# Three of eight node blocks of the first pass turned into split form, with VectorE adding up their column sums

### Which function is being tuned?

```python
h = relu(layernorm(x))
x = x + (adj.T @ h) / adj.sum(axis=0)[:, None]        # message: column sums of adj; inf becomes 0
h = relu(layernorm(x))
x = x + relu(D1 (adj + I) D1 h W1)                    # D1 = (row sums + 1 + 1e-8) ** -0.5
h = relu(layernorm(x))
x = x + relu(D2 (adj + I) D2 (h W2.T + b))
u = relu(layernorm(x))
for _ in range(3):
    v = mlp_uv(adj @ u)                               # three layers each, leaky relu
    u = mlp_vu(adj @ v)
x = x + v
```

### Which lines change?

In pass 0, from the second superchunk on, the first three (SPLIT) of the eight node blocks are computed in split form. One fp32r product covers all three, 384 columns, with features on partitions (`split_acc`), from h_hi, h_lo, hi and lo. The other five stay f32 matmuls. What comes with it:

- TensorE: per piece five f32 blocks and three fp32r matmuls of 384 columns, behind waits for ScalarE (`row_summed`) and VectorE (`sub_ready`). At slot 2 of the next superchunk `sum_split`: three f32 matmuls of one column on the summed pieces, and three transposes.
- VectorE: per piece `add_and_split`, an add of 384 columns to a running sum of the pieces (`piece_sum`) and a subtraction of 384 columns into lo. In superchunk 0 the low halves of the starting operand (`start_lo`). `invert_col_sums` is at slot 6 for both halves. One more memset.
- ScalarE: the high halves of the starting operand (`start_hi`) in superchunk 0, and at slot 3 a copy of 384 columns out of PSUM (`copy_split`). hi's buffers are reused only after TensorE is through with the piece (`pieces_used`).
- SP: kept loads move. Pass 0 makes four, behind k = 7, 15, 23, 31 of superchunk 0; twelve are made in pass 1, one every nine pieces from k = 4 of the first superchunk, each behind a wait for the end of pass 0.

```diff
 def first_pass(s):
...
-                    if n % 10 == 9 and n // 10 - 1 in range(H0_AT):
-                        load_kept(n // 10 - 1)
+                    if s == 0 and k in KEPT:
+                        load_kept(KEPT.index(k))
...
                 for k in range(KT):
+                    if p == 1 and (s * KT + k) % 9 == 4 and len(KEPT) + (s * KT + k) // 9 < SC * len(KEPT):
+                        eng.wait_ge(pieces_used, FIRST)
+                        load_kept(len(KEPT) + (s * KT + k) // 9)
                     if k in KEPT:
-                        if p == 1 and s == 0:
-                            eng.wait_ge(pieces_used, FIRST)
-                            for at in range(H0_AT + KEPT.index(k), SC * len(KEPT), len(KEPT)):
-                                load_kept(at)
                         continue
...
+            def copy_split(h, G, s):
+                if h == 1 or s == 0:
+                    return
+                eng.wait_ge(pieces_used, (G + 1) * PER)
+                eng.activation(cols[:, 0, 0:SPLIT, :].rearrange("p q f -> p (q f)"), split_acc(s), ACT.Copy)\
+                   .then_inc(split_copied, 1)
...
+                def add_and_split(k):
+                    n = G * PER + k
+                    piece = ring[:, n % RING, 0:SPLIT_COLS]
+                    eng.wait_ge(row_summed, n + 1)
+                    if k == 0:
+                        eng.tensor_scalar(piece_sum(s), piece, 1.0, None, ALU.mult).then_inc(piece_added, 1)
+                    else:
+                        eng.wait_ge(piece_added, n - KT)
+                        eng.tensor_tensor(piece_sum(s), piece_sum(s), piece, ALU.add).then_inc(piece_added, 1)
+                    if n >= KT + LO:
+                        eng.wait_ge(pieces_used, n - LO + 1)
+                    eng.tensor_tensor(lo[:, k % LO, 0:SPLIT_COLS], piece, hi[:, k % HI, 0:SPLIT_COLS].bitcast(F32),
+                                      ALU.subtract).then_inc(sub_ready, 1)
...
-                    for j in range(2 * TH):
-                        op = eng.matmul(nodes(s % 2, j), ring[:, n % RING, j * P:(j + 1) * P], h0[:, k, :],
-                                        start=k == 0 and j % 2 == 0, stop=k == KT - 1, skip_group_check=True)
+                    first, last = k == 0, k == KT - 1
+                    for j in range(SPLIT if s > 0 else 0, 2 * TH):
+                        op = eng.matmul(nodes(s, j), ring[:, n % RING, j * P:(j + 1) * P], h0[:, k, :],
+                                        start=first and (j % 2 == 0 or s > 0 and j == SPLIT), stop=last,
+                                        skip_group_check=True)
+                    if s > 0:
+                        if first and s == 1:
+                            eng.wait_ge(h_ready, HALVES)
+                        eng.wait_ge(row_summed, n + 1)
+                        eng.matmul(split_acc(s), b[:, k, :], hi[:, k % HI, 0:SPLIT_COLS], start=first, stop=False,
+                                   skip_group_check=True)
+                        eng.matmul(split_acc(s), a[:, k, :], hi[:, k % HI, 0:SPLIT_COLS], start=False, stop=False,
+                                   skip_group_check=True)
+                        eng.wait_ge(sub_ready, n - KT + 1)
+                        op = eng.matmul(split_acc(s), a[:, k, :], lo[:, k % LO, 0:SPLIT_COLS], start=False, stop=last,
+                                        skip_group_check=True)
...
+            def sum_split(h, G, s):
+                if h == 1 or s == 0:
+                    return
+                eng.wait_ge(piece_added, s * KT)
+                for q in range(SPLIT):
+                    eng.matmul(split_sum(s, q), piece_sum(s)[:, q * P:(q + 1) * P], ones[:, :], start=True, stop=True,
+                               skip_group_check=True)
+                eng.wait_ge(split_copied, s)
+                for q in range(SPLIT):
+                    op = eng.transpose(split_turned(s, q), cols[:, 0, q, :], ident[:, :])
+                op.then_inc(split_summed, 1)
```

More of the change, by code:

```diff
@@ L32 @@
 FIRST = SC * KT
+SPLIT = 3
+SPLIT_COLS = SPLIT * P
 LN_EPS = 1e-5
@@ L81, in build @@
         minus_half = sb("minus_half", [P, 2 * TH])
+        ones = sb("ones", [P, 1])
         inv_raw = sb("inv_raw", [P, 2, TH])
@@ L98, in acc, with nodes, node_sums, split_acc @@
             return ps[:, bass.ds((parity * 2 + h) * BANK + a, b - a)]
-        def nodes(parity, j, a=0, b=P + 1):
-            at = parity * 4 * BANK + j * NODE
+        def nodes(s, j, a=0, b=P + 1):
+            at = s % 2 * 4 * BANK + (BANK if s > 0 and j == SPLIT else j * NODE)
             return ps[:, at + a:at + b]
-        def node_sums(parity, h):
-            at = parity * 4 * BANK + h * TH * NODE
+        def node_sums(s, h):
+            at = s % 2 * 4 * BANK + h * TH * NODE
+            if h == 0 and s > 0:
+                return nodes(s, SPLIT, P, P + TH)
             return ps[:, at:at + TH * NODE].rearrange("p (q f) -> p q f", f=NODE)[:, :, P]
+        def split_acc(s):
+            at = s % 2 * 4 * BANK
+            return ps[:, at:at + SPLIT_COLS]
+        def split_turned(s, q):
+            at = s % 2 * 4 * BANK
+            return ps[:, at + SPLIT_COLS:at + BANK] if q == SPLIT - 1 else nodes(s, SPLIT, NODE + q * P, NODE + (q + 1) * P)
+        def split_sum(s, q):
+            return nodes(s, SPLIT, P + 1 + q, P + 2 + q)
+        def block_sum(s, h, q):
+            return (q + 1) % TH if h == 0 and s > 0 else q
         def tail(h, q=None):
@@ L124, in build @@
         consts_made = sem("consts_made")
+        sub_ready = sem("sub_ready")
+        piece_added = sem("piece_added")
+        split_copied = sem("split_copied")
+        split_summed = sem("split_summed")
         mw_split = sem("mw_split")
@@ L363, in sum_rows @@
                     eng.wait_ge(ring_landed[n % RING], 16 * (n // RING + 1))
-                    if n >= HI:
+                    if n >= KT + HI:
+                        eng.wait_ge(pieces_used, n - HI + 1)
+                    elif n >= HI:
                         eng.wait_ge(row_summed, n - HI + 1)
@@ L489, in _ @@
                 "start0": joined({max(j * TH - 2, 0): [lambda j=j: normed_hi(j, 0)] for j in range(HALVES)},
-                                 {KT - 1: [split_weights_hi]}),
-                "message": lambda G, s: {},
-                "message_end": lambda G, s: slots([(16, 23, weighted_hi)], G, s),
+                                 joined({j * TH + 1: [lambda j=j: start_hi(j)] for j in range(HALVES)},
+                                        {KT - 1: [split_weights_hi]})),
+                "message": lambda G, s: slots([(3, 3, copy_split)], G, s),
+                "message_end": lambda G, s: slots([(3, 3, copy_split), (16, 23, weighted_hi)], G, s),
                 "conv1": conv(d_inv1, (19, 28, scale_hw(False))),
@@ L511, in _ @@
             eng.memset(h0[:, :, P:P + 1], 1.0).then_inc(consts_made, 1)
+            eng.memset(ones[:, :], 1.0).then_inc(consts_made, 1)
             eng.memset(minus_half[:, :], -0.5).then_inc(consts_made, 1)
@@ L538, in norm_rows, with split_lo, start_lo @@
                 op.then_inc(normed[h], 1)
-            def split_lo(j, count, src, relu=False):
+            def split_lo(j, count, src):
                 eng.wait_ge(h_hi_ready, count + j + 1)
                 part = slice(j * TH, (j + 1) * TH)
-                eng.scalar_tensor_tensor(out=h_lo[:, part, :], in0=src, scalar=0.0 if relu else 1.0,
-                                         in1=h_hi[:, part, :].bitcast(F32), op0=ALU.max if relu else ALU.mult,
-                                         op1=ALU.subtract).then_inc(h_ready, 1)
+                eng.tensor_tensor(h_lo[:, part, :], src, h_hi[:, part, :].bitcast(F32), ALU.subtract)\
+                   .then_inc(h_ready, 1)
+            def start_lo(j):
+                split_lo(j, 0, h0[:, j * TH:(j + 1) * TH, 0:P])
             def start0_stats(j):
@@ L566, in start_steps @@
                         steps.setdefault(slot, []).append(lambda j=j, step=step: step(j))
+                for j in range(HALVES):
+                    steps.setdefault(j * TH + 3, []).append(lambda j=j: start_lo(j))
                 return steps
@@ L589, in bulk @@
                     eng.wait_ge(hi_ready, n - FIRST + 1)
-                    if n >= FIRST + LO:
-                        eng.wait_ge(pieces_used, n - LO + 1)
+                    eng.wait_ge(pieces_used, n - LO + 1)
                     eng.tensor_tensor(lo[:, k % LO, :], piece_source(k, s, G), hi[:, k % HI, :].bitcast(F32),
                                       ALU.subtract).then_inc(lo_ready, 1)
-                run(None if p == 0 else bulk, steps)
+                run(bulk if p > 0 else add_and_split if s > 0 else None, steps)
             def invert_col_sums(h, G, s):
                 eng.wait_ge(pieces_used, (G + 1) * PER)
-                eng.reciprocal(inv_raw[:, h, :], node_sums(s % 2, h)).then_inc(inv_step[h], 1)
+                if h == 0 and s > 0:
```

(8 more changed lines are left out.)

22 lines of the change are left out of this document (12 added, 10 removed).

### What did one profiled run look like?

One profiled execution on the slowest core, in us unless ns is written; L12 is line 12 of the kernel. 1 busy time (PEld: TensorE's weight loads), 2 busy tenths in 40 slices (PEclk: granted clock), 3 DMA queues, 4 the chain that ended last, 5 costly groups with the idle time before them and its releaser, 6 DMA issues.

```text
span 1597.2 us, 23042 instructions
## 1 busy us (share of the span) xinstructions
PE 1580.4 (99%) x8268; PEld 1347.5 (84%) x8268; DVE 1267.0 (79%) x1584; ACT 1282.3 (80%) x1605; POOL 130.8 (8%) x117
## 2 busy tenths in 40 slices
PE   7999999999999999999999999999999999999998
PEld 7999996888788887888888888888888888888886
DVE  4202139999999999988988889988898888988986
ACT  6666687788887787788888788888788888888885
POOL 2200121211412203000000000000000000000000
PEclk9999999999999999999999999999999999999999
DMA  9999999998888998989999889898989998989995
GB/s 333 346 326 323 321 319 353 321 321 306 269 308 303 319 307 300 315 304 315 303 310 306 301 301 317 309 305 302 303 303 316 307 308 303 304 302 314 327 325 169
DMA packets 142675, 492.85 MB, mean 309 GB/s; under 512 B 15441, under 2 KB 23633, under 8 KB 142561
## 3 DMA queue, kind: packets, MB, share of 16 engines
q1 hardware_dynamic: 134160, 486.86, 88.7%
q10 hardware_dynamic: 7920, 3.93, 0.8%
q0 software_dynamic: 480, 0.59, 0.1%
HBM read 489.23 MB, written 2.10 MB: 308 GB/s over the span
## 4 chain that ended last, share of the span: by engine, by line
PE 80%; DVE 3%; issue 1%; DMA 1%; POOL 0%; ACT 0%; DVEq 0%
PE ps L869 24%; PE ps L856 24%; PE ps L859 24%; PE ps L941 2%; DVE lo L593 2%; PE ps L924 1%; PE ps L923 1%; PE ps L922 1%; DMA ring<-in_adj_t 1%; POOL ring L799 0%; PE ps L906 0%; PE ps L885 0%; PE ps L899 0%; PE ps L892 0%; DVE rows L536 0%
## 5 line engine op out<-in xcount | busy, mean ns | idle before, releaser
L593 DVE TENSOR_TENSOR lo<-ring,hi 128x1024 fp32r<-128x1024 f32 x784 | 950.2, 1227 | 124.2 <-ACT hi L383 88.2
L383 ACT ACTIVATE hi<-ring 128x1024 fp32r<-128x1024 f32 x784 | 824.3, 1060 | 207.2 <-PE ps L869 176.5
L856 PE MATMUL ps<-hi,h_lo 128*128 128x512 f32 x1792 | 560.3, 394 | 0.3 <-ACT hi L383 0.3
L869 PE MATMUL ps<-lo,h_hi 128*128 128x512 f32 x1792 | 554.9, 391 | 2.5 <-DVE lo L593 1.8
L859 PE MATMUL ps<-hi,h_hi 128*128 128x512 f32 x1792 | 552.6, 390 | 0.0
L869 PEld LDWEIGHTS ps<-lo,h_hi 128*128 128x128 f32 x1792 | 334.0, 188 | 78.8 <-DVE lo L593 10.5
L859 PEld LDWEIGHTS ps<-hi,h_hi 128*128 128x128 f32 x1792 | 336.4, 188 | 70.9
L856 PEld LDWEIGHTS ps<-hi,h_lo 128*128 128x128 f32 x1792 | 330.1, 188 | 64.2 <-ACT hi L383 0.7
L837 PE MATMUL ps<-kept,ring 128*128 128x129 f32 x2048 | 230.3, 276 | 9.0 <-ACT kept L331 9.0
L837 PEld LDWEIGHTS ps<-kept,ring 128*128 128x128 f32 x2048 | 230.2, 193 | 9.0 <-issue 9.0
L366 ACT ACTIVATE hi<-ring 128x1024 fp32r<-128x1024 f32 x128 | 134.9, 1054 | 67.8 <-DMA ring<-in_adj 63.9
(11 more groups left out here) (78 smaller groups left out, 566.2 us busy)
## 6 DMA issues: line engine op xcount, KB each, us to landing
ring<-in_adj_t SPq DMA_DIRECT2D x784, 512.0 KB, 4.9
ring<-in_adj SPq DMA_DIRECT2D x128, 512.0 KB, 5.2
kept<-in_adj_t SPq DMA_DIRECT2D x16, 512.0 KB, 6.8
out<-xs ACTq DMA_DIRECT2D x8, 256.0 KB, 5.0
xs<-in_x ACTq DMA_DIRECT2D x7, 256.0 KB, 6.9
xs<-in_x SPq DMA_DIRECT2D x1, 256.0 KB, 3.7
mw<-in_L_gnn_uv_W POOLq DMA_DIRECT2D x3, 64.0 KB, 5.1
h_next<-in_L_gnn_vu_W POOLq DMA_DIRECT2D x2, 64.0 KB, 5.3
```

Of the source, the lines that this page charges most:

```text
L383: eng.activation(hi[:, k % HI, :], piece_source(k, s, G), ACT.Copy).then_inc(hi_ready, 1)
L593: eng.tensor_tensor(lo[:, k % LO, :], piece_source(k, s, G), hi[:, k % HI, :].bitcast(F32), ALU.subtract).then_inc(lo_ready, 1)
L856: eng.matmul(acc(s % 2, h), b[:, k, :], hi[:, k % HI, h * BANK:(h + 1) * BANK], start=first, stop=False)
L869: op = eng.matmul(acc(s % 2, h), a[:, k, :], lo[:, k % LO, h * BANK:(h + 1) * BANK], start=False, stop=last)
```

### What were the times without the change?

| | us |
|---|---|
| median of 3 runs | 1599.11 (1598.60 to 1599.48) |
| the profiled execution | 1599.15 |
| its span, first to last instruction | 1597.2 |
| TensorE busy | 1580.4 |
| VectorE busy | 1267.0 |
| ScalarE busy | 1282.3 |

### What happened to the run time?

The kernel now needs 0.63% less time.

The changed kernel takes 1589.13 us (median of 4 runs, 1588.79 to 1589.71), the kernel before 1598.90 in the same session; the ratio is 0.9937, 95% interval 0.9925 to 0.9949. So 9.8 us are gone where 6.6 were forecast.

The account below looks back on a forecast made before the run. TensorE, busy 1580.4 of 1597.2 us, was taken as the bound. The terms -15.1+2.0+2.0+4.0+0.5 = -6.6 us, against a median of 1599.11, gave 1592.5 us; range 1587 to 1598, the forecast's own 1589.5 to 1596.

Parts of the forecast that it names:

- The matmuls: TensorE, superchunks 1 to 3 of pass 0: a piece takes 1.630 us, 0.157 less; 96 pieces save 15.1 us.
- The third rival: TensorE in pass 0: a 384-column fp32r matmul costs 0.227 us like a 512-column one, total 1607 us; chance 0.07.
- The closing step: TensorE after each split superchunk: three one-column f32 matmuls and three transposes, 1.0 us, twice in pass 0: 2.0 us lost.
- VectorE in superchunk 3: Pass 0, superchunk 3: VectorE's work in the middle slots exceeds its lead, 2.0 us lost (0.5 to 5).
- VectorE's lead: Pass 0, superchunk 3: VectorE runs 3.8 us ahead of TensorE's use, less some 0.7 for waits in rings: 3.1.
- the need of the middle: Pass 0, superchunk 3, slots 6 to 20: VectorE needs 28.7 us against TensorE's 24.5.
- waits at the h_lo splits: VectorE, superchunk 3 of pass 0: 0.9 us added for waits that are all in the shadow before the change.
- The second rival: VectorE bounds superchunk 3 of pass 0, operations at 0.55 us without overlap: 3 us more, 1595.5 us; chance 0.16.
- The start of pass 1: First superchunk of pass 1: a kept load ahead of ring load 4 delays piece 4, 4.0 us lost (1 to 6).
- The rest of pass 1: Pass 1 after its start: a kept load every 9 steps may make pieces late behind GpSimd's adds, 0.5 us (0 to 3).

Follow-up runs that it names:

- The third operation: Changed kernel plus an unread 128-column subtraction per piece on VectorE, in superchunk 3 (1591.15 us) or, in another kernel, in superchunk 1 (1589.53 us); single runs.
- both edits: Changed kernel with GpSimd's last degree power behind three identity adds of pass 1 and kept loads from k = 7 instead of 4: 1586.78 us, ratio 0.9922.

### Why was the prediction right, term by term?

**The matmuls.** Forecast -15.1 us, measured 96 x (1.787-1.640) = -14.1. The mechanism was right, the 384-column matmul at 0.174 instead of 0.171. The third rival (no cheaper than 512 columns) is refuted, and switching between the two forms costs at most the few ns which a matmul is above its columns.

**The closing step.** Forecast +2.0, measured 2 x 0.94 = 1.9. In pass 1 it is again 0.9 us within piece 2; how much of that is hidden no run separates.

**VectorE in superchunk 3.** Forecast +2.0, measured 0. Three parts of the term were mis-sized. The first is VectorE's lead. I had 3.1 us, after 0.7 for waits in the rings; the low halves of the changed kernel are ready 3.9 us ahead of use at the quiet slots. The second is the need of the middle: from 3.9 down to 0.9 are 3.0 us, not my 4.2. The third is the 0.9 I had added for waits at the h_lo splits, which are 1.5 us in all and fall where there is lead. The third operation shows that the model behind it holds. The second rival had operations without overlap, and they do overlap: of 0.54 us each, the add and the subtraction of piece 17 start 0.47 apart (201.70 and 202.17). Its outcome, VectorE as the bound, was 0.9 us away all the same.

**The start of pass 1.** Forecast +4.0 for loads that stand ahead of ring load 4. Measured in the changed kernel: +2.7 for the gap and -0.65 for the superchunk (49.1 instead of 49.75), so +2.0. That it came out at the lower end of its +-2 is in part luck, as three things were off. First, its price: I took 7.7 us to land, from a load in a crowd of five. With the same order on the kernel before, load 4 took 4.5, and the whole cost 2.3; in the changed kernel the order alone costs 2.2. So the mechanism was right, and I had priced it at nearly double. Secondly, a cause is missing. I had followed ScalarE's shorter lead (hi's buffers wait for TensorE) and the last degree group, and had written that a smaller lead hides in the load's stall. It doesn't quite: the late power on GpSimd, ahead of the identity adds in its queue, opens a gap at the end of pass 0 that would cost 1.2 us by itself, and beside the stall it adds 0.5. Thirdly, with both causes away the superchunk takes 49.1 us where the kernel before took 49.75. No run says where these 0.7 us come from, and without them the term would have been 2.7.

**The rest of pass 1.** Forecast +0.5, measured 0.2 (50.57 instead of 50.40 us in its last superchunk), and the two kernels with the third operation, which have the same loads, take 50.33 and 50.39 there, so it is within what traces differ by. Seven more kept loads are free there.

Together -14.1+1.9+2.0+0.2 = -10.0. The traces have -10.1 over the stretch, +0.2 behind it and -0.3 from an earlier start of superchunk 1, which make the 10.2 us between the spans. Whole runs show 9.8. So the prediction was right in the gain and in the closing step. It took two losses too large by 2.0 us each, VectorE's through its lead and its need, and that of the start of pass 1 through ring load 4, against 1.0 us by which it took the matmuls too cheap. The range held because it was wide enough for both.

### What carries over to other kernels?

When an engine begins to read buffers which only a side result used before, follow the shortened lead through every in-order queue behind it, up to the next stage's first instruction: here a 1.64 us power on GpSimd, which nobody had needed soon, stood ahead of four adds that everybody needed. Two late things at one place are not added, and taking away one can show little; test them together before either is called harmless, and compare the sum of gap and what follows it, not the gap. Price a helper engine by its lead at the tightest slot, not by its busy share: 44 of 53 us left 0.9 us of lead, 46.5 of 52.5 us, spread more evenly, left 1.9, and 47 of 50 us left 0.65. All three were hidden. Only the lead says how near the edge each was.

### What did the runs show of the hardware?

In the profiled execution of the changed kernel the granted clock of TensorE fell after the 2.7 us gap to its lower level, 1.2 GHz: the windows show 0.63 and 0.81 on the mean, and the first two pieces of pass 1 took 2.25 us each instead of the 1.39 and 1.37 in the kernel with both edits.

```profile
229.40:232.00 2.60, 2.60 (x7) 1.80 (x8) 2.60 (x4) 2.60 (x3) 0.44 (x1) 0.63 0.99 384
232.00:236.00 4.00, 4.00 (x20) 3.30 (x19) 3.96 (x5) 2.47 (x4) 2.45 (x3) 0.81 1.03 413
```

In the traces with gaps of 0.9, 1.3 (twice) and 1.5 us it stayed at 1.00. It cost nothing that can be seen: gap and superchunk are 51.8 us in the one case (2.7+49.1) and 51.7 in another (1.3+50.4, the third operation in superchunk 1). As I read it, the loads and behind them VectorE (48.6 of 49.1 us busy) set the time there, and TensorE had slack; no run tests that by itself. It is probably not the rule either: over the whole span the mean granted clock is 0.998 in this execution and 1.00 in the changed kernel's three others, and this one was the shortest of the four.

A 512-column fp32r matmul costs 0.227 us among its like the earlier trace rows, while in a piece of eight f32 records and three of them the three take 1.59-8 x 0.1117 = 0.696, or 0.232 each. I have no run that says where the 5 ns come from.
